# Token-layout input of an audio tower: one load over 128 partitions per tile instead of two over 64

## The chip, the cores and the metric

The kernel runs on 1 core of one Trainium2 chip. The metric is the device time of one execution in microseconds (us). Times come from several runs, and one execution was recorded by the profiler.

## What is computed

The input `x` is (64 clips, 750 rows, 256 features), float32. The rows are padded with zeros to 47 blocks of 16. The first stage pools each block into one token, and this is the part that reads `x`:

```python
w = softmax(einsum('bnkd,do->bnko', blocks, w_proj_w)[..., 0] + w_proj_b)   # over the 16 rows
wmean = einsum('bnk,bnkd->bnd', w, blocks)
wvar = einsum('bnk,bnkd->bnd', w, (blocks - wmean) ** 2)
stats = concatenate([wmean, sqrt(wvar + 1e-8), blocks.max(axis=2)], -1)
h = layernorm(stats @ s_proj_w + s_proj_b) * ln_g + ln_b + pos_emb
```

After it come a recurrent attention layer with a residual, `h = h + attn(layernorm(h))`, and a mixture of experts with a shared part, `h = h + ffn(layernorm(h))`. The output is (64, 47, 256).

## The kernel before, in words

A tile is two token positions ("halves") of all 64 clips: 128 tokens on 128 partitions. There are 24 tiles (TILES); the last has only one real position, and its input is filled up with zeros. The work is a software pipeline over periods: in period k, tile k is loaded, tile k-1 has its logits and squares computed, tile k-2 its weighted sums, k-3 the token projection, k-4 keys, queries and values, k-5 the attention output and k-6 the feed-forward part and the result. Every engine has a function `period(at, k)` with its own order written out by hand, where `at(n)` is the tile that is n behind. The middle periods run in a hardware loop of two tiles a round.

Each tile's rows of `x` are read twice from HBM, in two layouts:

- `xt` (token layout, 128 partitions x 4096 floats): partition = half x 64 + clip, with the token's 16 rows of 256 features behind one another. VectorE takes the dot products with the projection vector from it (`dots`, L993, four parts of four rows) and the maxima (`maxima8`, L1002).
- `xx` (row layout): partition = quarter of a block x 32 + clip, four steps of 1024 floats. ScalarE squares it (`squares`, L556), and TensorE sums rows and squares with the softmax weights (L752).

Both have two buffers, by the parity of the tile.

All loads and stores are issued by SP on one queue. The order in a period is `window_of_loads`: first `store` of tile k-6 (L362, which waits for `h3ed`, VectorE's result at L1124), then `load_token_rows` of tile k (L304, which waits for `maxed8` of tile k-2), then `load_pos` of tile k-1 (L355), then `load_block_rows` of tile k (L321, four transfers, which wait for `summed` of tile k-2, TensorE's L752). At the start SP issues the constants, `load_first_rows` (tile 0's token rows in four parts of four rows, L312, so that the first dot products can begin early), tile 0's block rows, weights, tile 1's token rows, late rows, more weights, positions and tile 1's block rows. The last tile has loads of its own (`load_last_token_rows`, `load_last_block_rows`, L330 to L348).

The source of a block-row transfer is walked quarter first:

```python
src = x[bh * BL:(bh + 1) * BL, bass.ds((2 * t + tl) * BLOCK, BLOCK), :]
sp.dma_start(xx[p][:, 0, s * JR * D:(s + 1) * JR * D],
             src.rearrange("b (q j) d -> q b (j d)", q=Q)).then_inc(xx_in[p], 16)
```

A transfer raises its semaphore by 16 when it has landed. VectorE's `token_ready` waits for `first_in[part]` or `xt_in[p]`, ScalarE's `block_ready` for `xx_in[p]`.

VectorE's period begins with `dots` part 0 of tile k-1, has the other parts between the work of tiles k-5, k-3 and k-6, then `result` of tile k-6 (L1124), and ends with `maxima8` of k-1 and the state of k-4. ScalarE's period has the attention and feed-forward pieces of k-4 to k-6 first, then `squares` of k-1, and behind it exponentials, `mean_and_square` of k-2 (L575, L576) and `place_weights` (L568). On TensorE the output projection of k-5 (L828), the down projection of k-6 (L860) and the weighted sums of k-2 (L752) come in this order.

Of the kernel before, what the change touches and what calls it, by code (L numbers as in the profile page):

```python
# [29 lines left out]
CLIPS, ROWS, D = 64, 750, 256  # L30
BLOCK = 16
# [4 lines left out]
JR = 4  # L36
Q = BLOCK // JR
# [48 lines left out]
def audio_tower(nc, a, out):  # L86
    x = a["x"]
    with ExitStack() as ctx:
        def sb(name, *shape):
            return ctx.enter_context(nc.sbuf_tensor(name, list(shape), F32))  # L90

        def sem(name):
            return ctx.enter_context(nc.semaphore(name))
# [37 lines left out]
        xt = [sb(f"xt{i}", P, BLOCK * D) for i in range(2)]  # L131
# [80 lines left out]
        xt_in = [sem(f"xt_in{i}") for i in range(2)]  # L212
        xx_in = [sem(f"xx_in{i}") for i in range(2)]
        first_in = [sem(f"first_in{i}") for i in range(Q - 1)]
# [17 lines left out]
        def done(eng, name, tile, lag=0):  # L232

            value = tile[0] + 1 - lag
            if isinstance(value, int):
                if value < 1:
                    return
                value = min(value, TILES)
            eng.wait_ge(S[name], value)
# [24 lines left out]
        def is_tile(tile, n):  # L264

            return isinstance(tile[0], int) and tile[0] == n
# [9 lines left out]
        def token_ready(eng, tile, part):  # L276

            t, p, n = tile
            if is_tile(tile, TILES - 1):
                eng.wait_ge(last_xt_in, 16 * 3)  # L280
            elif is_tile(tile, 0) and part < Q - 1:
                eng.wait_ge(first_in[part], 32)
            else:
                eng.wait_ge(xt_in[p], 32 * (n + 1))

        def routed_tiles(eng, routed):

# [11 lines left out]
        def _(sp):  # L299
            def load_token_rows(tile):  # L300
                t, p, n = tile
                done(sp, "maxed8", tile, 2)
                for tl in range(2):
                    sp.dma_start(xt[p][tl * CLIPS:(tl + 1) * CLIPS, :],  # L304
                                 x[:, bass.ds((2 * t + tl) * BLOCK, BLOCK), :].rearrange("b r d -> b (r d)")).then_inc(xt_in[p], 16)

            def load_first_rows():
                for part in range(Q):
                    cols = slice(part * JR * D, (part + 1) * JR * D)
                    for tl in range(2):  # L310
                        rows_of = slice(tl * BLOCK + part * JR, tl * BLOCK + (part + 1) * JR)
                        sp.dma_start(xt[0][tl * CLIPS:(tl + 1) * CLIPS, cols], x[:, rows_of, :].rearrange("b r d -> b (r d)")  # L312
                                     ).then_inc(first_in[part] if part < Q - 1 else xt_in[0], 16)

            def load_block_rows(tile):
                t, p, n = tile
# [48 lines left out]
            def window_of_loads(at, k):  # L365
                if at(6):
                    store(at(6), 1 if is_tile(at(6), TILES - 1) else 2)
                if at(0):
                    load_last_token_rows(at(0)) if is_tile(at(0), TILES - 1) else load_token_rows(at(0))
                if at(1):  # L370
                    load_pos(at(1))
                if at(0):
                    load_last_block_rows(at(0)) if is_tile(at(0), TILES - 1) else load_block_rows(at(0))

            sp.dma_start(const[:], a["const"]).then_inc(early_in, 16)
            sp.dma_start(wproj[:], a["L0_tok_w_proj_w"].rearrange("d a -> a d").broadcast_to([P, D])).then_inc(early_in, 16)
            sp.dma_start(wproj_b[:], a["L0_tok_w_proj_b"].rearrange("(a n) -> a n", a=1).broadcast_to([P, 1])).then_inc(early_in, 16)
            load_first_rows()
            load_block_rows(tile_of(0, 0))
            sp.dma_start(mats[:, 0:n_sproj], a["mats"][:, 0:n_sproj]).then_inc(stats_in, 16)  # L380
            sp.dma_start(rows[:], a["rows"].broadcast_to([P, sum(ROWVECS)])).then_inc(stats_in, 16)
            load_token_rows(tile_of(0, 1))
            sp.dma_start(late[:], a["late_rows"].broadcast_to([P, sum(LATE_ROWS)])).then_inc(mats_in, 16)
            sp.dma_start(mats[:, n_sproj:], a["mats"][:, n_sproj:]).then_inc(mats_in, 16)
# [596 lines left out]
        def _(dve):  # L981
            def dots(tile, part):

                t, p, n = tile
                token_ready(dve, tile, part)
                if part == 0:
                    done(dve, "exped", tile, 1)
                    done(dve, "dot3", tile, 1)
                else:
                    done(dve, f"dot{part - 1}", tile)  # L990
                for j in range(JR):
                    c = part * JR + j
                    last = dve.tensor_tensor_reduce(out=product[:, j, :], in0=xt[p][:, c * D:(c + 1) * D], in1=wproj_p[:, 0:D],  # L993
                                                    scale=1.0, scalar=wproj_b[:, 0:1], op0=ALU.mult, op1=ALU.add,
                                                    accum_out=logit[:, c:c + 1])
                last.then_inc(S[f"dot{part}"], 1)
# [383 lines left out]
```

## Time and profile before

| | us |
|---|---|
| median of 3 runs | 938.38 |
| lowest and highest | 934.58, 943.59 |
| time of the profiled execution | 946.68 |
| its span in the profile | 944.7 |
| mean granted TensorE clock of it | 0.803 |

The span is the time between the first and the last recorded instruction. A share of an engine is its busy time over the span. The granted clock is in parts of TensorE's full 2.4 GHz. The DMA share is the mean busy share of the core's 16 DMA engines: 0.25 can be four engines at work all the time or all of them a quarter of it. "SPq" is SP's queue of instructions, here the issues of transfers.

### The profile page before, as it was taken

The page shows a single profiled execution, that of the slowest core. Times are in us where ns is not written, and L with a number is a line of the kernel's source. Part 1 is how long each engine was busy: PE and PEld are TensorE (multiplying, and loading weights), DVE is VectorE, ACT ScalarE, POOL GpSimd, SP SyncE. Part 2 cuts the span into 40 slices and gives each one's busy share as a digit, 9 for nine tenths or more (in the row PEclk, how much of TensorE's full clock was granted, in tenths as well). Part 3 has the DMA queues.
Part 4 walks back from the last instruction along what each step waited for, and adds up shares of the span by engine and source line. Part 5 has one row for each costly group of instructions (what it writes and reads, how often), then busy time and mean ns, then how long its engine had stood idle before and what let it go on. Part 6 is the DMA issues. An engine that isn't in the chain of part 4 may idle for free.

```text
span 944.7 us, 10432 instructions
## 1 busy us (share of the span) xinstructions
PE 591.7 (63%) x2530; PEld 340.9 (36%) x2530; DVE 520.0 (55%) x1609; ACT 422.0 (45%) x1096; POOL 282.2 (30%) x474
## 2 busy tenths in 40 slices
PE   0020255359927875775686749838956775798678
PEld 0000122225514542443344425514533443465243
DVE  4030426447825765574575748736846675656653
ACT  0030632635453574266347625744564366553112
POOL 0000125223412432342243324313422343444212
PEclk9995577588868777877896887868777977899969
DMA  6946356453556356536644563565456539201000
GB/s 162 208 160 143 111 115 144 119 127 108 148 110 159 112 144 144 150 108 149 152 136 121 151 149 109 147 137 149 132 129 156 154 110 224 69 7 57 11 4 0
DMA packets 26313, 116.28 MB, mean 123 GB/s; under 512 B 3174, under 2 KB 9782, under 8 KB 22710
## 3 DMA queue, kind: packets, MB, share of 16 engines
q1 hardware_dynamic: 26294, 116.07, 48.3%
q8 instruction: 7, 0.11, 0.1%
q14 instruction: 12, 0.10, 0.0%
HBM read 112.84 MB, written 3.09 MB: 123 GB/s over the span
## 4 chain that ended last, share of the span: by engine, by line
DMA 37%; SPq 20%; PE 15%; ACT 11%; issue 9%; DVE 8%; POOL 1%; DVEq 0%; ACTq 0%; POOLq 0%
DMA xx<-in_x 34%; SPq L321 13%; PE psum L775 4%; ACT weight L568 3%; DVE product L993 3%; DMA xx<-in_zeros 2%; SPq L355 2%; SPq L304 2%; PE psum L792 2%; PE psum L928 1%; SPq L362 1%; PE psum L752 1%; PE psum L937 1%; PE psum L847 1%; DVE bn L1029 1%
## 5 line engine op out<-in xcount | busy, mean ns | idle before, releaser
L556 ACT ACTIVATE xx<-xx 128x4096 f32<-128x4096 f32 x24 | 86.8, 3617 | 322.8 <-DMA xx<-in_x 314.8
L993 DVE CUSTOM_DVE_ANT_0 product<-xt,psum,wproj_b 128x256 f32<-128x256 f32 x384 | 161.5, 475 | 50.5 <-DMA xt<-in_x 48.3
L1023 DVE SCALAR_TENSOR_TENSOR mean_var<-psum,inv_sum,mean_sq 128x256 f32<-128x256 f32 x24 | 11.6, 484 | 259.3 <-ACT mean_sq L576 259.3
L792 PE MATMUL psum<-mats,aT 128*128 128x512 f32 x288 | 137.4, 601 | 0.9 <-ACT aT L622 0.9
L752 PE MATMUL psum<-xx,spread 128*32 128x512 f32 x768 | 90.3, 612 | 50.1 <-POOL spread L445 50.1
L835 PE MATMUL psum<-const,z 128*128 128x128 f32 x48 | 14.8, 407 | 164.0 <-ACT z L611 164.0
L426 POOL TENSOR_TENSOR neg_mean<-mv,const 128x1 f32<-128x1 f32 x48 | 11.2, 234 | 326.2 <-DVE mv L1034 326.2
L775 PE MATMUL psum<-mats,stats 128*128 128x256 f32 x288 | 89.8, 475 | 19.7 <-ACT stats L591 19.7
L775 PEld LDWEIGHTS psum<-mats,stats 128*128 128x128 f32 x288 | 67.9, 245 | 46.9 <-ACT stats L591 34.9
L568 ACT ACTIVATE weight<-expo 32x4 f32<-32x4 f32 x384 | 77.5, 202 | 4.2
L792 PEld LDWEIGHTS psum<-mats,aT 128*128 128x128 f32 x288 | 52.4, 189 | 58.6 <-issue 54.3
L768 PE MATMUL psum<-const,mean_var 128*128 128x128 f32 x96 | 25.8, 421 | 69.1 <-DVE mean_var L1023 69.1
L835 PEld LDWEIGHTS psum<-const,z 128*128 128x128 f32 x48 | 6.4, 185 | 171.3 <-ACT z L611 171.3
L752 PEld LDWEIGHTS psum<-xx,spread 128*32 128x32 f32 x768 | 22.9, 112 | 113.0 <-issue 62.2
L433 POOL TENSOR_TENSOR offset<-neg_mean,rstd 128x1 f32<-128x1 f32 x48 | 55.8, 1162 | 6.9
L429 POOL TENSOR_TENSOR rstd<-ve,const 128x1 f32<-128x1 f32 x96 | 53.1, 553 | 7.5
L1002 DVE TENSOR_TENSOR max<-xt 128x2048 f32<-128x2048 f32 x24 | 54.7, 2280 | 0.0
L461 POOL TENSOR_TENSOR late<-late 128x512 f32<-128x512 f32 x24 | 30.4, 1268 | 66.2 <-DVE late L1093 66.2
L841 PE MATMUL psum<-mats,zT 128*128 128x264 f32 x96 | 46.3, 632 | 1.9 <-ACT zT L643 0.5
L828 PE MATMUL psum<-mats,late 128*128 128x256 f32 x192 | 45.4, 379 | 0.0
L768 PEld LDWEIGHTS psum<-const,mean_var 128*128 128x128 f32 x96 | 16.6, 211 | 77.6 <-DVE mean_var L1023 77.6
L445 POOL TENSOR_TENSOR spread<-weight,const 128x512 f32<-128x512 f32 x24 | 26.1, 1086 | 55.9 <-ACT weight L568 55.9
(158 smaller groups left out, 1141.6 us busy)
## 6 DMA issues: line engine op xcount, KB each, us to landing
xx<-in_x SPq DMA_DIRECT2D x92, 512.0 KB
xt<-in_x SPq DMA_DIRECT2D x44, 1024.0 KB, 15.0
pos<-in_L_tok_pos_emb SPq DMA_DIRECT2D x48, 64.0 KB, 12.4
tower_out<-h SPq DMA_DIRECT2D x47, 64.0 KB, 2.7
mats<-in_mats SPq DMA_DIRECT2D x1, 2828.0 KB, 42.0
xt<-in_x SPq DMA_DIRECT2D x8, 256.0 KB, 6.7
xt<-in_experts SPq DMA_DIRECT2D x1, 2048.0 KB, 21.9
late<-in_late_rows SPq DMA_DIRECT2D x1, 1024.0 KB, 28.9
```

The costliest lines, as they stand in the source:

```text
L321: sp.dma_start(xx[p][:, 0, s * JR * D:(s + 1) * JR * D], src.rearrange("b (q j) d -> q b (j d)", q=Q)).then_inc(xx_in[p], 16)
L429: pool.tensor_tensor(rstd[i][:], ve[i][:], minus_half, ALU.pow).then_inc(S[f"rstd{i}"], 1)
L433: pool.tensor_tensor(offset[i][:], neg_mean[i][:], rstd[i][:], ALU.mult).then_inc(S[f"off{i}"], 1)
L556: act.activation(xx[p][:, 1, :], xx[p][:, 0, :], ACT.Square).then_inc(S["squared"], 1)
L568: last = act.activation(weight[q * BL:(q + 1) * BL, s * JR:(s + 1) * JR], expo[tile[1]][s * BL:(s + 1) * BL, q * JR:(q + 1) * JR], ACT.Copy)
L752: last = pe.matmul(bank[0][s * BL:(s + 1) * BL, :], spread[:, s, j, :], xx[p][:, :, col:col + D], start=(j == 0), stop=(j == JR - 1), tile ...
L775: last = pe.matmul(token_p[:, 0:D], stats[p][:, c, :], sproj[:, c, :], start=False, stop=(c == 5), skip_group_check=True)
L792: last = pe.matmul(to, aT[:, c, :], w[:, c, :], start=(c == 0), stop=(c == 1))
L828: last = pe.matmul(out_p[:, 0:D], oT[p][:, c, :], wo[:, c, :], start=False, stop=(c == NC - 1), skip_group_check=True)
L841: last = pe.matmul(bank[6][:, 0:E + D], zT[:, c, :], gate_up1[:, c, :], start=(c == 0), stop=(c == 1))
L993: last = dve.tensor_tensor_reduce(out=product[:, j, :], in0=xt[p][:, c * D:(c + 1) * D], in1=wproj_p[:, 0:D], scale=1.0, scalar=wproj_b[:, ...
L1002: dve.tensor_tensor(max8[:], xt[p][:, 0:half], xt[p][:, half:], ALU.max).then_inc(S["maxed8"], 1)
```

## The change

A tile's token rows come in one transfer, whose source is walked half, clip, then the 16 rows as one run, into all 128 partitions. Tile 0's four parts are changed likewise: four transfers instead of eight. The values that are waited for are halved.

```diff
             elif is_tile(tile, 0) and part < Q - 1:
-                eng.wait_ge(first_in[part], 32)
+                eng.wait_ge(first_in[part], 16)
             else:
-                eng.wait_ge(xt_in[p], 32 * (n + 1))
+                eng.wait_ge(xt_in[p], 16 * (n + 1))
...
                 done(sp, "maxed8", tile, 2)
-                for tl in range(2):
-                    sp.dma_start(xt[p][tl * CLIPS:(tl + 1) * CLIPS, :],
-                                 x[:, bass.ds((2 * t + tl) * BLOCK, BLOCK), :].rearrange("b r d -> b (r d)")).then_inc(xt_in[p], 16)
+                sp.dma_start(xt[p][:], x[:, bass.ds(2 * t * BLOCK, 2 * BLOCK), :].rearrange("b (tl r) d -> tl b (r d)", tl=2)).then_inc(xt_in[p], 16)
...
                     cols = slice(part * JR * D, (part + 1) * JR * D)
-                    for tl in range(2):
-                        rows_of = slice(tl * BLOCK + part * JR, tl * BLOCK + (part + 1) * JR)
-                        sp.dma_start(xt[0][tl * CLIPS:(tl + 1) * CLIPS, cols], x[:, rows_of, :].rearrange("b r d -> b (r d)")
-                                     ).then_inc(first_in[part] if part < Q - 1 else xt_in[0], 16)
+                    sp.dma_start(xt[0][:, cols], x[:, 0:2 * BLOCK, :].rearrange("b (tl r) d -> tl b (r d)", tl=2)[:, :, cols]
+                                 ).then_inc(first_in[part] if part < Q - 1 else xt_in[0], 16)
```

## Rows read from the trace of the kernel before

**Rows 1.** The page's head and its slices, 40 equal parts of the span, in tenths.

```profile
span 944.7 us, 10432 instructions
...
PE 591.7 (63%) x2530; PEld 340.9 (36%) x2530; DVE 520.0 (55%) x1609; ACT 422.0 (45%) x1096; POOL 282.2 (30%) x474
...
DMA  6946356453556356536644563565456539201000
```

**Rows 2.** The chain that ended last, by line, as shares of the span.

```profile
DMA xx<-in_x 34%; SPq L321 13%; PE psum L775 4%; ACT weight L568 3%; DVE product L993 3%; DMA xx<-in_zeros 2%; SPq L355 2%; SPq L304 2%; PE psum L792 2%; PE psum L928 1%; SPq L362 1%; PE psum L752 1%; PE psum L937 1%; PE psum L847 1%; DVE bn L1029 1%
```

**Rows 3.** The table of waits: us in total, times, longest.

```profile
ACT xx L556 <- DMA xx<-in_x: 314.8, 22, 41.7
DVE mean_var L1023 <- ACT mean_sq L576: 259.3, 24, 32.1
```

**Rows 4.** Line L556, tiles 0, 1, and 22 with 23; the last numbers are starts.

```profile
L556 ACT ACTIVATE xx<-xx x1: 3617/3617/3617, 48.8 to 48.8; 128x4096 f32<-128x4096 f32 x1
...
L556 ACT ACTIVATE xx<-xx x1: 3616/3616/3616, 97.8 to 97.8; 128x4096 f32<-128x4096 f32 x1
...
L556 ACT ACTIVATE xx<-xx x2: 3616/3616/3616, 786.1 to 813.1; 128x4096 f32<-128x4096 f32 x2
```

**Rows 5.** Windows, all engines; the last three columns are clock, DMA share, GB/s.

```profile
412.00:424.00 12.00, 11.26 (x53) 7.49 (x56) 10.21 (x42) 5.52 (x14) 5.43 (x9) 1.00 0.26 105
446.00:456.00 10.00, 10.00 (x44) 6.98 (x47) 8.33 (x36) 4.54 (x12) 4.57 (x8) 1.00 0.26 106
36.00:54.00 18.00, 0.00 (x0) 0.00 (x0) 0.00 (x0) 6.38 (x10) 0.00 (x0) 1.00 1.02 258
392.00:404.00 12.00, 3.64 (x22) 1.22 (x14) 2.48 (x5) 3.49 (x1) 1.29 (x2) 0.74 0.98 196
424.00:426.00 2.00, 2.00 (x24) 0.52 (x16) 1.97 (x5) 0.00 (x0) 1.00 (x4) 1.00 0.87 229
```

**Rows 6.** DMA issues: count, KB each, median us from issue to landing.

```profile
xx<-in_x SPq DMA_DIRECT2D x92, 512.0 KB
xt<-in_x SPq DMA_DIRECT2D x44, 1024.0 KB, 15.0
pos<-in_L_tok_pos_emb SPq DMA_DIRECT2D x48, 64.0 KB, 12.4
tower_out<-h SPq DMA_DIRECT2D x47, 64.0 KB, 2.7
mats<-in_mats SPq DMA_DIRECT2D x1, 2828.0 KB, 42.0
...
late<-in_late_rows SPq DMA_DIRECT2D x1, 1024.0 KB, 28.9
...
rows<-in_rows SPq DMA_DIRECT2D x1, 772.0 KB, 31.5
mats<-in_mats SPq DMA_DIRECT2D x1, 768.0 KB, 13.7
...
const<-in_const SPq DMA_DIRECT2D x1, 215.5 KB, 2.6
wproj<-in_L_tok_w_proj_w SPq DMA_DIRECT2D x1, 128.0 KB, 3.4
```

**Rows 7.** Timeline of one period on VectorE, TensorE and SP: start and duration in us.

```profile
410.71 0.48 DVE L993 CUSTOM_DVE_ANT_0 product<-xt,psum,wproj_b 128x256 f32<-128x256 f32 x1
...
418.51 1.89 PE L828 MATMUL psum<-mats,late 128*128 128x256 f32 x8
420.24 1.03 PE L860 MATMUL psum<-mats,gT 128*128 128x256 f32 x4
422.92 3.64 PE L752 MATMUL psum<-xx,spread 128*32 128x512 f32 x32
...
422.22 0.41 DVE L1124 TENSOR_TENSOR h<-psum,h 128x256 f32<-128x256 f32 x1
...
424.44 1.33 SPq L304 DMA_DIRECT2D xt<-in_x  x2
```

## The prediction

> **What bounds the kernel now.** Start with the page's slices [rows 1]. No compute engine is near full: TensorE's matmuls are busy for 63% of the span, VectorE for 55%. The DMA line looks harmless too, at about half. The chain that ended last speaks more clearly: its largest entry is the DMA of `xx<-in_x` with 34%, and the queue's own issues of the same loads at L321 add 13%, while TensorE's largest line has 4% [rows 2]. The table of waits says where this bites: ScalarE stands 314.8 us, 22 times, in front of the squares of L556 until `xx` has landed, and VectorE then waits 259.3 us for ScalarE's L576, which stands behind the squares in ScalarE's order [rows 3]. So once per tile everything stops for `xx`. The starts of L556 give the period: tile 0 at 48.8, tile 1 at 97.8, tile 22 at 786.1 and tile 23 at 813.1 [rows 4], so (786.1 - 97.8)/21 = 32.8 us per tile.
>
> Why should 2 MB of `xx` take so long when DMA is half idle? The windows show it [rows 5]. From 412 to 424 us and from 446 to 456 us, where only the four `xx` loads of one tile are left, the DMA share is 0.26 and the rate 105 to 106 GB/s. Four transfers of 512 KB stand queued there one behind another, and yet the share does not rise: they all run on the same quarter of the 16 engines, 4 engines at 105/4 = 26.3 GB/s each. From 392 to 404 us, where the two `xt` transfers run, the share is 0.98 at 196 GB/s, so those use all 16, at 12.3 GB/s each. The code has one difference that fits: the source of an `xx` load is walked quarter first (`q b (j d)`, outermost count 4), that of an `xt` load clip first (outermost count 64). The destination has 128 partitions for the first and 64 for the second. I read this as: a transfer is dealt out along the outermost count of its source, so 4 gives 4 engines.
>
> The Trainium skill states this as a rule, on its page "DMA: Bandwidth & Descriptors", section "Why a DMA increments its semaphore by 16 and not by 1": a transfer goes to the largest number of engines, at most 16, that divides the outermost non-unit count of both access patterns, and they are the lowest-numbered ones. The trace agrees for 4 (share 0.26).
>
> **The change part by part.**
>
> The payload stays: 2 x 1024 KB of `xt` per tile [rows 6], with the same 16 KB rows. What changes is the walk of the source: it was `b (r d)`, outermost 64, and is now `tl b (r d)`, outermost 2. By the reading above each `xt` load now runs on 2 engines. The same holds for the four first transfers, which get 512 KB each.
>
> Price of the new transfer: 2097 KB over 2 engines is 1.049 MB each, at 26.3 GB/s 39.9 us. Before, each engine had 0.131 MB of it, which the shared stretch of 392 to 404 us carries in 10.7 us at 12.3 GB/s. The rate of one engine is the one unknown here. Its lower bound is that of 16 together, 12.3 GB/s (85.6 us per tile); its upper bound is the 26.5 of the window 446 to 456, as no row shows a faster engine. I take 26.3, since with 2 to 4 engines at work the state is that of the `xx` windows.
>
> Does that stand beside the `xx` loads or behind them? They are issued on the same queue of SP, and I take it that the 2 engines are among the 4 of `xx`, since four transfers in a row never spread beyond one quarter. Then engines 0 and 1 carry per tile 39.9 us of `xt`, 4 x 512 KB / 4 = 0.524 MB or 19.9 us of `xx`, and of two `pos` and two result transfers of 64 KB each a sixteenth, 16 KB or 0.6 us: **60.4 us per tile**, against 32.8 now. Nothing hides this: these engines are already the bound. Their load today is 19.9 + 10.7 + 0.6 = 31 us of the period of 32.8.
>
> Is the queue kept fed at that pace? SP issues the `xt` load of the next tile only behind the store of L362, which waits for the result of L1124. In VectorE's program that stands behind most of the dot products on the `xt` before. Today the dots begin at 410.71, L1124 at 422.22, and the next `xt` is issued at 424.44 [rows 7]: 13.7 us. From 424 to 426 us the share is already 0.87 [rows 5]. So a new `xt` reaches the engines 39.9 + some 1 us for the landing + 13.7 + 2 = 56.6 us after the last `xx` ended, and `xx` occupies them up to 60.4. Spare: 3.8 us. TensorE will idle longer; its granted clock averages 0.74 in 392 to 404 and reaches 1.00 in 412 to 424 [rows 5], that is it falls to the lower level of 1.2 GHz after idling. At that level the two groups that stand before L1124 on it, L828 with 1.89 and L860 with 1.03 us [rows 7], may cost 2.9 us more. It is tight, but it holds. The `xx` load of a tile waits for L752 of two tiles ago, which begins 12.2 us after the dots and takes 3.6, ahead of the end of its 39.9 us `xt` predecessor; no loss there.
>
> The small edits: one issue less per tile on SP, 1.33/2 = 0.67 us [rows 7], and four less at the start. It is worth nothing, since SP then waits for the full queue or for L1124. The waits' values (16 for 32) change no order. ScalarE, TensorE, GpSimd and VectorE execute the same instructions. If the cover went, that is if 16 engines stayed in use, the 0.67 us per tile would be the whole gain, at most 24 x 0.67 = 16 us.
>
> The start: the engines' work up to the landing of tile 1's `xx`, summed over engine 0 [rows 6]: a sixteenth of const (215.5 KB), wproj (128), mats (768 and 2828), rows (772), late (1024) and pos (128) is 366 KB; half of both tiles' `xt` is 2048 KB; a quarter of both tiles' `xx` is 1024 KB. Together 3438 KB or 3.52 MB, 134 us at 26.3 GB/s. While the other 12 engines move their share of mats, rows and late (5392 KB x 12/16 = 4.14 MB) all share: at the 258 GB/s of 36 to 54 us that is 21 us in which engine 0 runs at 16.1 and loses 8 us; at 196 GB/s it is 28 us at 12.3 and 15 us lost. I take 12. With 2 us before the first bytes, tile 1's squares start at about 148 us (97.8 before).
>
> The end: tile 23 is loaded as before; from tile 22's squares to tile 23's it is 27.0 us and from there to the end 944.7 - 813.1 = 131.6 us [rows 1, 4]. Tile 23's own loads are some 18 us of engine 0's time, so the compute of a period sets this step, and I keep both.
>
> **Sum:** 148 + 21 x 60.4 (1268) + 27 + 131.6 = 1575 us of span. The profiled execution's time is 2.0 us over its span (946.68 and 944.7), so 1577. The median of the runs is 938.38, 8.3 us below the profiled one; I take the same off: **1568 us**, 67% slower.
>
> **The rivals.**
>
> *The queue runs dry each tile.* If landing, VectorE and the slow clock need 4 us more than my 56.6 + 2.9, the period is about 64 us: 21 x 3.6 = 76 us more, 1645. For it speaks the thin margin; against it, that part of ScalarE's and TensorE's work is done ahead while VectorE waits for `xt`.
>
> *The 2 engines are not among the 4 of `xx`.* Then `xx` lies beside `xt`, and the loop is 39.9 + 1 + 13.7 + 2 = 56.6 us per tile. The start loses a tile of `xx` or two less, so about 1568 - 21 x 3.8 - 40 = 1450. Nothing in the trace speaks for it.
>
> *All 16 engines stay in use: not slower.* If the dealing goes by the 128 partitions of the destination, or over rows, the new transfer takes what the two took, and the issue of 0.67 us is saved where SP's L304 is in the chain (2% of it). The time is 922 to 940, say 934. It decides as soon as the share during `xt` stays near 1. Against it stands that `xx` has 128 partitions too and gets 4 engines.
>
> On this side is another line of the same page of the Trainium skill, section "Rules for kernel authors": two transfers to disjoint partition halves serialize, so "Use one 128-partition transfer". By it the change costs nothing or gains these few microseconds, 934; the trace neither shows nor excludes it, but it has to give way if the outermost count decides.
>
> **How the numbers follow.** My forecast (2 engines, shared, queue fed) has 0.80, the dry queue 0.08, separate engines 0.04, all 16 engines 0.08. The likeliest gives 1568. The unknown start (8 to 15 us, and issues that stall), the rate (26 to 26.5, and some shared stretches) and the margin give it 1520 to 1620; taking in the dry queue and part of the separate case, the range is 1480 to 1660. A difference under about 1% can't be told from none here. The 0.08 of all 16 engines is split into 0.03 faster by over 1% and 0.05 within 1%; slower by over 1% has 0.92.
>
> **What would show it.** Right: windows in mid-kernel with a share of about 0.13 and some 53 GB/s for `xt` alone, up to 0.25 where `xx` runs on the other two engines; starts of L556 60 us apart; VectorE waiting some 25 us per tile in front of L993 for `xt<-in_x`; a lower mean clock. Wrong in the period only: an `xt` issue at L304 after the last `xx` bytes, with the share at 0 between. Wrong altogether: a share near 1 during `xt` and L556 every 33 us.

## The result, and the profile after

The changed kernel takes 1616.64 us (median of 3 runs, 1616.61 to 1618.43) against 938.38: the ratio is 1.723, with a 95% interval of 1.709 to 1.736. The forecast was 1568 us with a range of 1480 to 1660.

The page of the changed kernel (most line numbers are smaller by 4: L317 is the issue of `xx`, L552 the squares, L989 the dot products; L303 is the issue of `xt`), to be read against [rows 1, 2]:

```profile
span 1614.7 us, 10390 instructions
...
PE 640.2 (40%) x2530; PEld 359.1 (22%) x2530; DVE 518.6 (32%) x1609; ACT 422.9 (26%) x1096; POOL 280.4 (17%) x474
...
DMA  1511112111111111112111121121121111124100
...
SPq L317 31%; DMA xx<-in_x 14%; SPq L351 6%; DVE product L989 3%; DMA xt<-in_x 3%; SPq L303 1%; SPq L308 1%; DMA xx<-in_zeros 1%; PE psum L788 1%; DVE bn L1025 1%; SPq L358 1%; PE psum L924 1%; SPq L379 1%; DVE max L998 1%
```

VectorE and ScalarE have the busy time they had. What changed is the DMA line: one or two tenths instead of about half. The chain puts 31% on SP's issues of `xx`: in the period from 511 to 573 us the four of them together are stretched to 45.2 us, where they took 11.0 in the kernel before (at 427 us). I read this as SP standing before a full queue.

Windows of the changed kernel; as in [rows 5], the last three columns are granted clock, DMA share and GB/s. The last line is the middle of the kernel before, for comparison:

```profile
532.00:542.00 10.00, 4.44 (x18) 3.43 (x18) 0.00 (x0) 3.35 (x9) 0.00 (x0) 0.84 0.13 54
562.00:568.00 6.00, 5.16 (x11) 2.80 (x12) 5.85 (x24) 1.26 (x3) 3.68 (x4) 0.55 0.26 104
145.70:1456.00 1310.30, 511.64 (x1942) 287.62 (x1942) 408.69 (x1269) 348.62 (x897) 227.25 (x363) 0.66 0.19 72
...
174.00:755.00 581.00, 402.91 (x1712) 237.75 (x1712) 358.12 (x1113) 298.36 (x787) 196.32 (x324) 0.79 0.53 136
```

In the first, only `xt` is under way: share 0.13, that is 2 engines of 16, at 54/2 = 27 GB/s each. The single DMA records of the trace show it row by row: in this window there are only rows of 16 KB, two at a time, and each takes 0.611 us. In the second the share is 0.26, as it was before in the `xx` stretches. Over the whole middle of the kernel it is 0.19 at 72 GB/s, where it was 0.53 at 136.

The squares answer to [rows 4]; the table of waits to [rows 3]:

```profile
L552 ACT ACTIVATE xx<-xx x1: 3616/3616/3616, 71.0 to 71.0; 128x4096 f32<-128x4096 f32 x1
...
L552 ACT ACTIVATE xx<-xx x2: 3616/3616/3616, 519.5 to 580.9; 128x4096 f32<-128x4096 f32 x2
...
L552 ACT ACTIVATE xx<-xx x1: 3616/3616/3616, 1393.2 to 1393.2; 128x4096 f32<-128x4096 f32 x1
...
L552 ACT ACTIVATE xx<-xx x1: 3616/3616/3616, 1460.6 to 1460.6; 128x4096 f32<-128x4096 f32 x1
...
L552 ACT ACTIVATE xx<-xx x1: 3619/3619/3619, 1483.3 to 1483.3; 128x4096 f32<-128x4096 f32 x1
```

```profile
DVE product L989 <- DMA xt<-in_x: 768.0, 26, 66.0
...
ACT xx L552 <- DMA xx<-in_x: 411.1, 22, 67.3
DVE mean_var L1019 <- ACT mean_sq L572: 254.4, 24, 24.1
```

Tile 1's squares start at 145.7 us and tile 21's at 1393.2: 62.4 us per tile, where it was 32.8. The new wait is VectorE's, 768 us in front of the dot products for `xt`; ScalarE's wait for `xx` grew by 96 us only, because `xx` now ends 20 us behind `xt` in the same queue and the rest of its delay has already been spent at the dots.

### The profile page after: what moved, and what is told of

The parts are those of the page before. It is cut to its first block, busy times and chain, and to the rows that moved or that the text cites. A ratio compares the mean times of both kernels' runs of the same rounds, so it can differ in the third digit from the quotient of the medians.

```text
span 1614.7 us, 10390 instructions
## 1 busy us (share of the span) xinstructions
PE 640.2 (40%) x2530; PEld 359.1 (22%) x2530; DVE 518.6 (32%) x1609; ACT 422.9 (26%) x1096; POOL 280.4 (17%) x474
## 4 chain that ended last, share of the span: by engine, by line
SPq 43%; DMA 18%; another core or an unknown queue 18%; DVE 8%; PE 5%; issue 5%; ACT 2%; DVEq 0%; POOL 0%; ACTq 0%; POOLq 0%
SPq L317 31%; DMA xx<-in_x 14%; SPq L351 6%; DVE product L989 3%; DMA xt<-in_x 3%; SPq L303 1%; SPq L308 1%; DMA xx<-in_zeros 1%; PE psum L788 1%; DVE bn L1025 1%; SPq L358 1%; PE psum L924 1%; SPq L379 1%; DVE max L998 1%
## 5 line engine op out<-in xcount | busy, mean ns | idle before, releaser
L989 DVE CUSTOM_DVE_ANT_0 product<-xt,psum,wproj_b 128x256 f32<-128x256 f32 x384 | 161.8, 477 | 769.9 <-DMA xt<-in_x 768.0
L788 PE MATMUL psum<-mats,aT 128*128 128x512 f32 x288 | 172.8, 733 | 514.1 <-DVE state L1083 513.6
L552 ACT ACTIVATE xx<-xx 128x4096 f32<-128x4096 f32 x24 | 86.8, 3616 | 414.7 <-DMA xx<-in_x 411.1
L788 PEld LDWEIGHTS psum<-mats,aT 128*128 128x128 f32 x288 | 60.6, 225 | 588.0 <-issue 334.0
L602 ACT ACTIVATE psum<-rows 128x256 f32<-128x256 f32 x24 | 9.3, 387 | 543.9 <-DVE half_tanh L1108 543.9
L435 POOL TENSOR_TENSOR carried<-state,decay 128x256 f32<-128x256 f32 x24 | 17.4, 725 | 615.7 <-DVE state L1083 615.7
L824 PE MATMUL psum<-mats,late 128*128 128x256 f32 x192 | 53.4, 427 | 0.0
L748 PEld LDWEIGHTS psum<-xx,spread 128*32 128x32 f32 x768 | 22.7, 111 | 134.0 <-POOL spread L441 72.6
L758 PE MATMUL psum<-const,max 128*128 128x128 f32 x48 | 10.1, 296 | 86.7 <-DVE max L1007 86.7
```

The lines of the kernel that those rows point to most:

```text
L552: act.activation(xx[p][:, 1, :], xx[p][:, 0, :], ACT.Square).then_inc(S["squared"], 1)
L748: last = pe.matmul(bank[0][s * BL:(s + 1) * BL, :], spread[:, s, j, :], xx[p][:, :, col:col + D], start=(j == 0), stop=(j == JR - 1), tile ...
L788: last = pe.matmul(to, aT[:, c, :], w[:, c, :], start=(c == 0), stop=(c == 1))
L824: last = pe.matmul(out_p[:, 0:D], oT[p][:, c, :], wo[:, c, :], start=False, stop=(c == NC - 1), skip_group_check=True)
```

## The experiments

Theory: a transfer is dealt out to the engines along the outermost count of its source, and `xt` with 2 has two engines, which are among the four of `xx`. Each run was timed beside the kernel before on the same chip (its median was 932 to 941 us). Runs 1, 5 and 12 put the rows of `xt` into other partitions than the rest of the kernel takes them from, so they leave out that the tokens of `xt` and `xx` belong together; the bytes that they move are the same. Where "one execution" is said, there is a single time and no interval.

**1. The same single transfer with the clip outermost**

```diff
-x[:, bass.ds(2 * t * BLOCK, 2 * BLOCK), :].rearrange("b (tl r) d -> tl b (r d)", tl=2)
+x[:, bass.ds(2 * t * BLOCK, 2 * BLOCK), :].rearrange("b (tl r) d -> b tl (r d)", tl=2)
```

(And the same for tile 0's four parts.)

> One transfer per tile into all 128 partitions, as in the changed kernel, but its source is walked clip, half, 16 rows (outermost count 64 instead of 2). The rows land in other partitions (2 x clip + half), so the tokens of xt and xx don't belong together; bytes, rows, transfers and all instructions are those of the changed kernel. My theory (the outermost count of the source deals out the engines): all 16 engines take part, a DMA share near 1 while xt is loaded, the squares 32 to 33 us apart, 925 to 945 us. Rival (one transfer over 128 partitions of 16 KB rows is slow in itself, whatever the walk): squares 62 us apart, about 1617 us.

Measured: 839.15 us, ratio to the kernel before 0.901 (0.893 to 0.910). The rival is out: a single transfer over 128 partitions costs nothing. But the expectation of 925 to 945 us missed as well: the time is 10% less than that of the kernel before. Windows of this run, same columns:

```profile
314.00:318.00 4.00, 2.82 (x12) 1.28 (x10) 1.82 (x5) 3.93 (x15) 0.00 (x0) 1.00 0.99 422
322.00:334.00 12.00, 11.69 (x42) 8.32 (x42) 9.46 (x43) 6.35 (x14) 5.24 (x8) 0.85 0.26 105
```

The `xx` stretch is the same as ever (0.26, 105). The `xt` stretch has the share of 1 that it had before the change, but at 422 GB/s instead of 196: each engine moves 26.4 instead of 12.3. So a transfer over 128 partitions has a real gain in it, and the walk of the source that the change chose eats it up. Runs 5 and 12 look for where it comes from.

**2 and 3. The kernel before, with the 64 clips written as 2 x 32 or 4 x 16**

```diff
-x[:, bass.ds((2 * t + tl) * BLOCK, BLOCK), :].rearrange("b r d -> b (r d)")
+x[:, bass.ds((2 * t + tl) * BLOCK, BLOCK), :].rearrange("(g b) r d -> g b (r d)", g=2)
```

> The kernel before, two transfers over 64 partitions per tile, but the 64 clips of the source are written as 2 x 32 (outermost count 2; the order of the rows and their places are unchanged). Theory of the outermost count: 2 engines per transfer, mid-kernel as the changed kernel: squares 61 to 63 us apart, 1580 to 1620 us (only the first loads stay as before, worth some 20 us). Rival (the change is slow because one transfer covers 128 partitions or two halves): 938 us, as nothing of that is here. It would also be 938 us if the two counts are joined into one of 64 before the engines are chosen.

> As the run before, but the 64 clips written as 4 x 16 (outermost count 4). Theory: 4 engines, the same as those of xx: per tile 0.524 MB of xt and 0.524 MB of xx each, 1.049 MB at 25.8 GB/s = 40.7 us and 0.9 for the small ones, 41.6 us per tile; tile 1's squares at about 105; 105 + 21 x 41.6 + 27 + 132 = 1138 us, share 0.25 throughout. If the engines of xt were others than those of xx: about 33 us per tile and 950 us with a share up to 0.5. Rival: 938 us.

Measured, one execution each: 929.04 and 933.29 us, the time of the kernel before. So the count as it is written in the kernel does not decide: both forecasts by it, 1580 to 1620 and 1138 us, missed. The way out that the first expectation had named is that the two counts, which lie evenly behind one another in memory, are joined into one of 64 before the engines are chosen. The windows fit that (`xt` stretches with shares of 0.95 and 1.01), but nothing here shows the joining itself. The halves of the change can't be joined with the clips in this way (16 rows apart, the clips 750 rows apart). So the test of the theory is the pair of the changed kernel and run 1.

**4. Only tile 0's four transfers changed**

> Only the second part of the change: tile 0's token rows in four transfers over 128 partitions (outermost count 2), all later tiles as before. Theory: only the start is later. Tile 0's squares at about 70 us (48.8 before), tile 1's at about 115 (97.8 before), then 32.8 us per tile: 945 to 965 us. Rival (the first loads hide behind the weights' loads): 938 us.

Measured: 960.70 us, ratio 1.023 (1.014 to 1.032). The squares of its first two tiles, whose starts were 48.8 and 97.8 [rows 4]:

```profile
L554 ACT ACTIVATE xx<-xx x1: 3616/3616/3616, 80.5 to 80.5; 128x4096 f32<-128x4096 f32 x1
...
L554 ACT ACTIVATE xx<-xx x1: 3617/3617/3617, 128.6 to 128.6; 128x4096 f32<-128x4096 f32 x1
```

Tile 1's squares start 31 us later, where the expectation had 17, and the whole is 28 us slower by the medians; the interval allows 13 to 30. So some 30 of the 678 us belong to the first loads at most; the rest is the loop.

**5. Clip outermost again, but two transfers by columns**

```diff
-sp.dma_start(xt[p][:], x[...].rearrange("b (tl r) d -> b tl (r d)", tl=2)).then_inc(xt_in[p], 16)
+for part in range(2):
+    cols = slice(part * 2048, (part + 1) * 2048)
+    sp.dma_start(xt[p][:, cols], x[...].rearrange("b (tl r) d -> b tl (r d)", tl=2)[:, :, cols]).then_inc(xt_in[p], 16)
```

> The clip-outermost walk of the first run (rows land in other partitions), but again two transfers of 1024 KB per tile, each over all 128 partitions with half of the columns. If the gain of that run (839 us) comes from writing both halves of the partitions at once, nothing is lost: DMA share near 1 at over 400 GB/s in the xt stretches, 835 to 850 us. If it comes from one transfer instead of two, it falls back to 925 to 945 us at about 200 GB/s.

Measured, one execution: 837.04 us, and 426 GB/s in a window of an `xt` stretch:

```profile
316.00:318.00 2.00, 1.35 (x6) 0.48 (x4) 0.40 (x1) 1.98 (x9) 0.00 (x0) 1.00 1.02 426
```

The number of transfers is not the gain.

**12. Clip outermost, two transfers by partitions** (in place of the single transfer of run 1)

```diff
+for part in range(2):
+    sp.dma_start(xt[p][part * CLIPS:(part + 1) * CLIPS, :],
+                 x[part * BL:(part + 1) * BL, bass.ds(2 * t * BLOCK, 2 * BLOCK), :].rearrange("b (tl r) d -> b tl (r d)", tl=2)).then_inc(xt_in[p], 16)
```

> As the run with two transfers by columns (837 us): clip-outermost walk, 32 KB of one clip in a row, rows land in other partitions. Only the cut differs: clips 0 to 31 into partitions 0 to 63, clips 32 to 63 into partitions 64 to 127. If the 420 GB/s of those runs come from writing both halves of the partitions at once, this one falls back to about 200 GB/s in the xt stretches and 920 to 945 us. If they come from the walk through HBM (two 16 KB rows of a clip side by side), it stays at 830 to 850 us.

Measured: 932.79 us, ratio 0.997 (0.991 to 1.003), and in its `xt` stretches

```profile
388.00:396.00 8.00, 3.13 (x18) 1.05 (x10) 2.14 (x3) 0.91 (x1) 0.93 (x2) 0.92 1.05 235
```

Same walk through HBM, same number of transfers as run 5, and the rate is back at 235. What makes 422 GB/s is that one transfer writes all 128 partitions, those on both sides of 64. A transfer into 64 partitions has all 16 engines at work, each at half its speed: by the single DMA records a row of 16 KB takes 1.27 us here in the median and 0.611 in run 1. Is it the number of partitions or the side of 64? No run writes 64 partitions taken from both sides, but the transfers of run 8, into 32 partitions each, reach 234 GB/s, no less than those into 64.

The Trainium skill explains this on its page "SBUF — State Buffer", section "Door 1: The DMA port swizzle (why `[64,N]` ≈ `[32,N]`)": bit 6 of the partition number picks one of two ports of a cluster, so partitions 0 to 63 reach 8 of 16 ports. The runs agree: 196 to 235 GB/s for a half, 422 to 426 for both.

**6. The changed kernel with `xx` over all 16 engines**

```diff
-for s in range(ST):
-    tl, bh = s // 2, s % 2
-    src = x[bh * BL:(bh + 1) * BL, bass.ds((2 * t + tl) * BLOCK, BLOCK), :]
-    sp.dma_start(xx[p][:, 0, s * JR * D:(s + 1) * JR * D],
-                 src.rearrange("b (q j) d -> q b (j d)", q=Q)).then_inc(xx_in[p], 16)
+for tl in range(2):
+    src = x[:, bass.ds((2 * t + tl) * BLOCK, BLOCK), :].rearrange("(h b) (q j) d -> q b h (j d)", h=2, q=Q)
+    for q in range(Q):
+        sp.dma_start(xx[p][q * BL:(q + 1) * BL, 0, 2 * tl * JR * D:(2 * tl + 2) * JR * D].rearrange("p (h n) -> p h n", h=2),
+                     src[q]).then_inc(xx_in[p], 16)
```

> The changed kernel with the xx loads dealt to all 16 engines: eight transfers of 256 KB per tile, each one quarter (32 partitions) of one half, source walked clip first (outermost count 32), same data in the same place. This takes 0.39 MB per tile off engines 0 and 1. If they are the bound by their bytes alone, the period falls to 41.0 + some 8 + 0.9 = 50 us. If now the loop through VectorE ends last (xt landed, dots, result, store, next xt issue), it is 41 + 1 + 13.7 + 2 = 58 us: 120 + 21 x 58 + 27 + 132 = 1497, so 1490 us. Rival (xt's 2 engines never shared with xx): no change, 1617.

Measured, one execution: 1515.40 us. The squares, and a window between two loads of `xt`:

```profile
L552 ACT ACTIVATE xx<-xx x3: 3618/3619/3622, 514.6 to 633.9; 128x4096 f32<-128x4096 f32 x3
...
574.00:578.00 4.00, 4.00 (x23) 2.00 (x25) 3.93 (x18) 3.66 (x2) 1.56 (x5) 1.00 0.00 0
```

(633.9 - 514.6)/2 = 59.7 us per tile. Its time fell by 101 us, so `xx` did stand in the way of `xt`, on the same engines. But the period fell only to 59.7, not to the 50 that the bytes on two engines give: now the loop through VectorE and SP ends last, 1.7 us longer than my 58. The window shows its mark, a share of 0 until SP issues the next `xt` at 578.78. This loop is longer here than it was in the changed kernel, since by the DMA records `xt` itself is under way for 45 us: rows of `xx` now come between its rows on the same two engines.

**7. The changed kernel with the token load ahead of the store**

> The changed kernel with the token load issued ahead of the store in each period, so that it no longer waits for VectorE's result. Theory (the slower of the two engines always has work queued, 61.4 us of it per tile): no change, 1610 to 1620 us. Rival (the 1.9 us per tile that the forecast missed are gaps until the next xt is issued): period 60.4 us, 1575 us.

Measured, one execution: 1627.96 us. No gain, rather 11 us more. The 2 us per tile by which the forecast was short are not gaps in which the queue waits for the next `xt`. What costs the 11 us was not looked for.

**8. The kernel before with `xx` over 16 engines** (the diff of run 6, on the kernel before)

> The kernel before with the xx loads over all 16 engines, eight transfers of 256 KB as above. Theory (the 4 engines of xx bound the kernel before): 4.2 MB per tile over all engines at 200 GB/s is 21 us, less than the compute of a period, some 25 us; squares 25 to 27 us apart, 770 to 800 us. Rival (writes to 32 partitions at a time are no faster than 4 engines): 930 us.

Measured: 738.24 us, ratio 0.791 (0.781 to 0.801). That is below the expected 770 to 800. Two windows:

```profile
314.00:322.00 8.00, 7.31 (x31) 5.16 (x30) 7.15 (x30) 3.85 (x11) 3.69 (x4) 0.99 1.05 234
...
300.00:302.00 2.00, 2.00 (x18) 0.50 (x20) 1.97 (x7) 2.00 (x1) 1.36 (x4) 1.00 0.00 0
```

The long stretches at 105 GB/s are gone, all engines run at 234 GB/s, and once per period they are idle. This confirms the reading of the kernel before by undoing its cause: the four engines with `xx` were what bounded it. (The run also halves the size of a transfer and doubles their number; that this alone would gain was not tested.)

**9 to 11. The halves in turn**

```diff
-for tl in range(2):
-    sp.dma_start(xt[p][tl * CLIPS:(tl + 1) * CLIPS, :], x[...].rearrange("b r d -> b (r d)")).then_inc(xt_in[p], 16)
+for part in range(Q):
+    cols = slice(part * JR * D, (part + 1) * JR * D)
+    for tl in range(2):
+        sp.dma_start(xt[p][tl * CLIPS:(tl + 1) * CLIPS, cols], x[...].rearrange("b r d -> b (r d)")[:, cols]).then_inc(xt_in[p], 16)
```

This is run 9. Run 10 is run 8 with another order of the quarters, and run 11 has both:

```diff
-for q in range(Q):
+for q in (0, 2, 1, 3):
```

> The kernel before, but each tile's token rows come in eight transfers of 256 KB, four column parts, the two partition halves in turn; all are walked clip first (outermost count 64), all data in its place. Theory (a transfer into 64 partitions is held to about 200 GB/s by what one half of the partitions can take, and engines that run into the next transfer write the other half): in the xt stretches the rate rises above 250 GB/s, the time falls towards the 839 us of the 128-partition form: 840 to 910 us. If the engines keep in step and write one half at a time, it stays at 930 to 945.

> The kernel before with xx over 16 engines (738 us), with the four quarters of each half issued in the order 0, 2, 1, 3, so that transfers to partitions 0 to 63 and 64 to 127 take turns. Theory (neighbouring transfers overlap and use both halves): 700 to 730 us. If they don't overlap, 738.

> Both of the above: xx over 16 engines in the order 0, 2, 1, 3, and xt in eight transfers with the halves in turn. Sixteen transfers per tile at 0.6 us are 10 us of SP's queue, under the 24 us of a period. Theory: DMA no longer the bound, the squares as far apart as the compute needs, about 24 us: 690 to 720 us. If neither order helps, 738 to 745.

Measured: run 9 889.96 us, ratio 0.941 (0.931 to 0.950). Run 10 736.71, ratio 0.785 (0.778 to 0.791), not distinguishable from run 8. Run 11 716.56, ratio 0.764 (0.758 to 0.770). A stretch of full queues in run 9 and one in run 11:

```profile
454.00:460.00 6.00, 3.53 (x20) 1.21 (x12) 2.33 (x4) 5.77 (x11) 0.83 (x1) 1.00 0.99 255
```

```profile
324.00:334.00 10.00, 9.69 (x27) 6.63 (x28) 6.46 (x29) 6.17 (x14) 4.63 (x7) 0.67 1.04 245
```

`xt` in turns takes 50 us off the kernel before and 20 off run 10. (These runs also cut its transfers from 1024 to 256 KB; what the order does and what the size was not taken apart.) But the rates of 245 to 255 GB/s stay far below the 422 of run 1; I read this as the engines mostly still writing one half at a time, which no run shows directly. The order of `xx` alone brought nothing: the 700 to 730 us expected of run 10 missed. Run 11 beats both kernels: it takes 24% less time than the one before.

## Why the prediction was right, point by point

**Two engines, by the outermost count: right.** The share of 0.13 at 54 GB/s in the changed kernel shows two, and run 1, which differs from the changed kernel in the walk of the source alone (and so in the partition that a row lands in), has all 16. Runs 2 and 3 add a limit: it is not the count as written, and most likely the one left after joining.

**They are shared with `xx`: right.** Taking `xx` off them (run 6) saved 101 us. The rival of separate engines expected 1450 us for the changed kernel and no change in run 6.

**The start: right in sum.** Tile 1's squares are at 145.7, 148 forecast. How far the parts were right is not shown. In run 4 the first loads alone delayed them by 31 us, where the expectation of that run, made after the forecast, had 17.

**60.4 us per tile: short by 2.0.** The measured 62.4 is (1393.2 - 145.7)/20. This is the term of the sum that was mis-sized, and it is 39.5 of the 49 us between 1568 and 1616.6. Within one short period the pieces came close: from the squares at 519.5 to the first dot product at 560.67 it is 41.2 us, where 39.9 + 1 stood, and from there to the next squares at 580.9 it is 20.2, where 19.9 and 0.6 stood.

```profile
560.67 0.48 DVE L989 CUSTOM_DVE_ANT_0 product<-xt,psum,wproj_b 128x256 f32<-128x256 f32 x1 [30.91 <-DMA xt<-in_x]
...
570.57 0.41 DVE L1120 TENSOR_TENSOR h<-psum,h 128x256 f32<-128x256 f32 x1
...
572.70 0.63 SPq L303 DMA_DIRECT2D xt<-in_x  x1
```

That period is one of the short ones, 61.4 us; they run up to 64.0. The rate of 26.3 GB/s was not too high. The DMA records from 207 to 1330 us, 18 periods, have a row of 16 KB of `xt` at 0.611 us in the median and a row of 4 KB of `xx` at 0.159, and 64 x 0.611 + 128 x 0.159 + 0.6 = 60.1 us, close to the forecast's 60.4. But the means are 0.640 and 0.175: a few rows take up to 1.7 us, and they are the missing time. What stretches them stays open. The forecast could have seen the gap: its own sum for the kernel before was 31 of 32.8 us, short by as much, and there too the rows of `xx` take 0.181 in the mean and 0.159 in the median. Run 7 speaks against gaps in the queue, and so do the records of the later of the two engines (next point).

**The queue stays fed: right, with more room than forecast.** From the dots to the issue of the next `xt` it is 572.70 - 560.67 = 12.0 us, where I took over 13.7. That put the next `xt` on the queue 8 us ahead of the end of `xx`, where 3.8 were forecast. The records show something that the forecast did not have: the two engines do not keep step. One begins this `xt` at 574.1, after a gap of 1 to 2 us, the other at 580.8, when its `xx` rows are through. The transfer has landed only when the later one is done, and in the records that engine always has work. The lower clock cost little: L824 and L856 had 2.20 and 1.03 us in this period (1.89 and 1.03 in [rows 7]). VectorE waits 768/24 = 32 us per tile for `xt`, where the forecast's sign was some 25.

**The end: two errors against each other.** The last period before tile 22's squares is 67.4 us (1393.2 to 1460.6): tile 23's loads, which use all 16 engines, begin while one engine still has rows of tile 22's `xx`, and halve its speed: these rows take 0.333 us in the median from 1448 to 1458, after 0.159 before. I had not priced that (7 us). Tile 23 then follows after 22.7 us instead of 27.0. The tail is 131.4 us, as forecast 131.6.

```profile
1446.00:1458.00 12.00, 5.41 (x38) 1.74 (x30) 4.47 (x10) 0.00 (x0) 1.94 (x5) 0.87 0.91 191
```

Together -2.3 (start) + 39.5 + 7.0 - 4.3 - 0.2 = 39.7 us between the summed span of 1575 and the 1614.7 measured. The 8 us that I took off for the median weren't there: the changed kernel's runs agree within 2 us, and its profiled execution, 1616.64, is their median.

**The rival of all 16 engines** had a price of 934 us. With all 16 engines the time is 839 (run 1). That price was wrong: I took it that the new transfer would take what the two took, because share and rate of one `xt` stretch were all that [rows 5] show. A share near 1 with 12.3 GB/s per engine, beside 26.3 in the `xx` stretches, was in these rows, and I read it as the rate of 16 engines together without asking what else it could be.

## What to carry to other kernels

Look at how a transfer's source is walked before joining transfers: its outermost count decided how many engines took part, here 2 for 2, 4 for 4 and 16 for 32 or 64; counts that lie evenly behind one another seem to count as one (runs 2 and 3). Windows of DMA share and GB/s show it at once: here a flat 0.26 with several transfers queued was four engines, and a share near 1 with half the rate per engine was a write into one half of the partitions. The best load here had both, a large outermost count and partitions on both sides of 64. It asks for a partition order of clip and half (2 x clip + half), which the rest of the kernel would have to follow; no run has that whole kernel. And when a sum of engine times falls short of the measured period before the change, carry the gap over to the period after it.

## What the runs showed that was not expected

Sixteen engines reached 422 to 442 GB/s into 128 partitions and 196 to 235 into 64, with a busy share near 1 in both. The share of busy time thus says nothing about speed: an engine that moves at half its rate counts as busy all the same. And dealing the `xx` loads out to 16 engines, in twice as many transfers, each into 32 partitions, was worth some 200 us of 938, although every figure on DMA in the profile's page (48% of 16 engines) had looked comfortable.
